# Skipped columns summed in halves over 64 items, clearing moved out of the space between two passes, energies ahead of projections

### What does this kernel compute?

```python
v = _split_heads(values @ Wv.T)          # values = keys = ctx_1024, (32, 1601, 128)
k = _split_heads(keys @ Wk.T)            # 16 heads of 8
q = _split_heads(query @ Wq.T)           # query = layernorm(x), (32, 64, 128)
energy = jnp.einsum('bhqd,bhkd->bhqk', q, k)
energy = jnp.where(mask == 0, jnp.float32(1e-20), energy)
attention = jax.nn.softmax(energy / jnp.sqrt(jnp.float32(HEAD_DIM)), axis=3)
out = jnp.einsum('bhqk,bhkd->bhqd', attention, v)
```

### What was edited?

It makes three edits. The 705 skipped columns of a batch are loaded and summed in two parts, 353 with one of the first 32 items and 352 with one of the items numbered 33 to 64 (from 0), into two columns that are added at the end; the first three loads are issued ahead of the wait for the worklist. The clearing of state and the filling of xs go to GpSimd at the kernel's start, the bias on x_all goes to GpSimd behind its first blocks of the second pass (which now wait for the split of the maxima), and four products for decay masks move on VectorE from ahead of the first pass to behind the split. In the first pass TensorE issues the energies of item i-1 ahead of the projections of item i. Left out below are declarations and changed bounds of loaded values.

```diff
--- before.py
+++ after.py
@@ -44,6 +44,10 @@
 SUMTRIPS = B // R
+HALF = (ACTKEYS + 1) // 2
+HALFTRIPS = SUMTRIPS + 1
+LASTHALF = 2 * HALFTRIPS
+LEAST = LASTHALF + 1
 ITEMS = B * WINDOWS + 4
...
@@ -324,33 +330,38 @@
 
+            for s in range(R):
+                sp.dma_start(hkA[s][:], ctxT[s, :, 0:HALF]).then_inc(s_hk[s], 16)
             sp.wait_ge(s_tab, 1)
-            n = sp.value_load(npairs[0:1, 0:1], min_val=SUMTRIPS + 2, max_val=B * WINDOWS // R + 1)
+            n = sp.value_load(npairs[0:1, 0:1], min_val=LEAST, max_val=B * WINDOWS // R + 1)
 
             def windows(t):
                 return [(ctxT[bass.ds(b, 1), :, bass.ds(k0, KW)].rearrange("a p n -> p (a n)"),
                          mask[bass.ds(b, 1), bass.ds(k0, KW)].rearrange("a n -> (a n)").partition_broadcast(P))
                         for b, k0 in zip(words(sp, BATCH_, R * t, B - 1), words(sp, START_, R * t, SK - KW))]
 
-            def headA(i):
-                return ctxT[bass.ds(i, 1), :, 0:ACTKEYS].rearrange("a p n -> p (a n)")
+            def headA(i, second):
+                lo, hi = (HALF, ACTKEYS) if second else (0, HALF)
+                return ctxT[bass.ds(i, 1), :, lo:hi].rearrange("a p n -> p (a n)")
 
             def headB(i):
                 return ctxT[bass.ds(i, 1), :, ACTKEYS:ACTKEYS + CHUNKS * KW].rearrange("a p (c n) -> p (a c) n", n=KW)
             for s, (cols, held_keys) in enumerate(windows(0)):
                 sp.dma_start(cw[s][:], cols).then_inc(s_cw[s], 16)
                 sp.dma_start(mk[s][:], held_keys).then_inc(s_mk[s], 16)
-            for s in range(R):
-                sp.dma_start(hkA[s][:], headA(s)).then_inc(s_hk[s], 16)
-            def fill_a(it, sums):
+            def fill_a(it, sums, second=False):
                 for s, (cols, held_keys) in enumerate(windows(it + 1)):
                     sp.wait_ge(s_v, R * it + 1 + s)
                     sp.dma_start(cw[s][:], cols).then_inc(s_cw[s], 16)
                     sp.wait_ge(s_kTm, R * it + 1 + s)
                     sp.dma_start(mk[s][:], held_keys).then_inc(s_mk[s], 16)
                     if s < sums:
-                        sp.wait_ge(s_sumA, R * it + 1 + s)
-                        sp.dma_start(hkA[s][:], headA(R * it + R + s)).then_inc(s_hk[s], 16)
+                        if second:
+                            sp.wait_ge(s_sumA, R * it + s)
+                            sp.dma_start(hkA[s][:, 0:ACTKEYS - HALF], headA(R * it + R + s - R * HALFTRIPS, True)).then_inc(s_hk[s], 16)
+                        else:
+                            sp.wait_ge(s_sumA, R * it + 1 + s)
+                            sp.dma_start(hkA[s][:], headA(R * it + R + s, False)).then_inc(s_hk[s], 16)
             with sp.Fori(0, SUMTRIPS - 1) as it:
@@ -359,7 +370,12 @@
                 sp.dma_start(dst[:], src).then_inc(s_wb, 16)
-            with sp.Fori(SUMTRIPS, n - 1) as it:
+            sp.wait_ge(s_sumA, B)
+            fill_a(HALFTRIPS - 1, R, True)
+            with sp.Fori(HALFTRIPS, LASTHALF - 2) as it:
+                fill_a(it, R, True)
+            fill_a(LASTHALF - 2, B - R * SUMTRIPS, True)
+            with sp.Fori(LASTHALF - 1, n - 1) as it:
                 fill_a(it, 0)
...
@@ -499,11 +515,14 @@
                 pool.memset(vb[s][:, KVC - KW:VPAD], 0.0).then_inc(s_init, 1)
+            pool.memset(state[:], 0.0).then_inc(s_init, 1)
+            pool.tensor_copy(xs[:, :, D:D + 1].rearrange("p t c -> p (t c)"), pair2[:]).then_inc(s_rows, 1)
+            pool.tensor_copy(xs[:, :, D + 2:D + 4], pair2[:].unsqueeze(2).to_broadcast([P, TILES, 2])).then_inc(s_rows, 1)
 
 
             pool.wait_ge(s_tab, 1)
             pool.wait_ge(s_qT, TOK // 512)
-            n = pool.value_load(npairs[0:1, 0:1], min_val=SUMTRIPS + 2, max_val=B * WINDOWS // R + 1)
+            n = pool.value_load(npairs[0:1, 0:1], min_val=LEAST, max_val=B * WINDOWS // R + 1)
 
@@ -519,9 +538,12 @@
             firsts = words(pool, BATCH_, 0, B - 1)
+            pool.wait_ge(s_split, 3)
             for s in range(R):
                 pool.wait_ge(s_E, R * n)
                 blocks_of(firsts[s], s).then_inc(s_q8b, 1)
+            pool.wait_ge(s_wb, 176)
+            pool.tensor_tensor(x_all[:], x_all[:], bo_s[:].unsqueeze(1).to_broadcast([P, TILES, P]), ALU.add).then_inc(s_rows, 1)
             with pool.Fori(0, n - 1) as it:
...
@@ -615,9 +637,9 @@
                 for s in range(R):
-                    keys_values(R * it + s, s, 16 * it + 16, peeled and it == 0 and s == 0)
                     if not (peeled and it == 0 and s == 0):
                         energy(R * it + s - 1, (s + 2) % R, not (peeled and R * it + s - 1 < R))
+                    keys_values(R * it + s, s, 16 * it + 16, peeled and it == 0 and s == 0)
             trip_a(0, True)
...
@@ -924,11 +946,14 @@
                     if s < sums:
-                        act.wait_ge(s_hk[s], 16 * it + 16)
+                        k = i - R * HALFTRIPS if second else i
+                        before = len(range(s, B, R)) - HALFTRIPS if second else 0
+                        width = ACTKEYS - HALF if second else HALF
+                        total = ws2[:, bass.ds(k, 1)] if second else ws[:, bass.ds(k, 1), 0:1].rearrange("p a c -> p (a c)")
+                        act.wait_ge(s_hk[s], 16 * it + 16 + 16 * before)
                         if not (first and s == 0):
-                            act.wait_ge(s_sumA, i)
-                        act.activation(hkjunk[:], hkA[s][:], ACT.Copy, accum_out=ws[:, bass.ds(i, 1), 0:1].rearrange("p a c -> p (a c)"))\
-                           .then_inc(s_sumA, 1)
+                            act.wait_ge(s_sumA, i - 1 if second else i)
+                        act.activation(hkjunk[:, 0:width], hkA[s][:, 0:width], ACT.Copy, accum_out=total).then_inc(s_sumA, 1)
                     if s == R - 1:
@@ -938,10 +963,13 @@
             values(SUMTRIPS, B - R * SUMTRIPS)
-            with act.Fori(SUMTRIPS + 1, n) as it:
+            with act.Fori(HALFTRIPS, LASTHALF - 1) as it:
+                values(it, R, second=True)
+            values(LASTHALF - 1, B - R * SUMTRIPS, second=True)
+            with act.Fori(LASTHALF, n) as it:
                 values(it, 0)
 
-            act.wait_ge(s_init, R + 2)
+            act.wait_ge(s_init, R + 3)
             for t in range(3):
...
@@ -1165,24 +1190,21 @@
             dve.tensor_copy(mt[:, 2], mres[1][:]).then_inc(s_split, 1)
-            v.step(dve.memset(state[:], 0.0))
-            dve.wait_ge(s_wb, 176)
-            v.step(dve.tensor_tensor(x_all[:], x_all[:], bo_s[:].unsqueeze(1).to_broadcast([P, TILES, P]), ALU.add))
-            v.link(dve.tensor_copy(xs[:, :, D:D + 1].rearrange("p t c -> p (t c)"), pair2[:]))
-            v.step(dve.tensor_copy(xs[:, :, D + 2:D + 4], pair2[:].unsqueeze(2).to_broadcast([P, TILES, 2])))
             dve.wait_ge(s_emx, 1)
             v.link(dve.tensor_tensor(esk[:], esk[:], flag[:].unsqueeze(1).to_broadcast([P, PAIRS, B]), ALU.mult))
             v.link(dve.tensor_tensor(nesk[:], esk[:], ind_s[:, :, SUMS].unsqueeze(1).to_broadcast([P, PAIRS, B]), ALU.mult))
+            dve.wait_ge(s_dcy, 3 + 2 * MH)
+            for q_, (m, pw_) in enumerate(((upD, powU), (up, powU), (loD, powL), (loO, powL))):
+                v.step(dve.tensor_tensor(m[:], shape2[:, q_, :].unsqueeze(1).to_broadcast([P, MH, S]), pw_[:], ALU.mult))
             mid = v.n
 
             def add(i, s, b, sums, arrived, first=False):
                 dve.wait_ge(s_pv, i + 1)
-                if not first:
-                    dve.wait_ge(s_add, i)
+                dve.wait_ge(s_add, i) if not first else dve.wait_ge(s_init, R + 2)
                 cell = state[:, bass.ds(b, 1), :, :].rearrange("p a j n -> p (a j n)")
                 dve.tensor_tensor(cell, cell, PVB[:, 0:2 * P], ALU.add).then_inc(s_add, 1)
                 if sums:
-                    dve.wait_ge(s_hk[s], arrived + 16 * len(range(s, B, R)))
+                    dve.wait_ge(s_hk[s], arrived + 32 * len(range(s, B, R)))
                     dve.tensor_reduce(ws[:, bass.ds(i, 1), 1:SUMS].rearrange("p a c -> p (a c)"), hkB[s][:], AX.X, ALU.add)\
@@ -1203,7 +1225,8 @@
             dve.wait_ge(s_sumB, B)
-            dve.wait_ge(s_sumA, B)
+            dve.wait_ge(s_sumA, 2 * B)
+            v.link(dve.tensor_tensor(ws[:, :, 0], ws[:, :, 0], ws2[:], ALU.add))
             v.link(dve.tensor_tensor(wprod[:], ws[:], ind_s[:, :, 0:SUMS], ALU.mult))
@@ -1235,6 +1258,8 @@
                 s = k % 2
+                if k == 0:
+                    dve.wait_ge(s_rows, 3)
                 dve.wait_ge(s_x1, k + 1)
```

More of the change, by code:

```diff
@@ L170, in build @@
             mk = [sb(f"mk{s}", [P, KW], I32, stack=st1) for s in range(R)]
-            hkA = [sb(f"hkA{s}", [P, ACTKEYS], stack=st1) for s in range(R)]
-            hkjunk = sb("hkjunk", [P, ACTKEYS], stack=st1)
+            hkA = [sb(f"hkA{s}", [P, HALF], stack=st1) for s in range(R)]
+            hkjunk = sb("hkjunk", [P, HALF], stack=st1)
```

(17 more changed lines are left out.)

### Where does the old version spend its time?

The page is one execution under the profiler, slowest core; times in us unless marked ns, Lnnn a source line. Parts: engine busy times, 40 slices in busy tenths (PEclk is TensorE's granted clock), DMA queues, the critical chain, the costliest instruction groups (busy, mean ns, idle before and its releaser), DMA issues.

```text
span 777.6 us, 23202 instructions
## 1 busy us (share of the span) xinstructions
PE 578.6 (74%) x7465; PEld 422.6 (54%) x7466; DVE 446.1 (57%) x1377; ACT 249.6 (32%) x619; POOL 268.2 (34%) x320
## 2 busy tenths in 40 slices
PE   1588877888479999999775949939849824787870
PEld 1276666777123333333664937838838724676760
DVE  4656666888855551111679588487497452343334
ACT  1555552222134444444023234124124102232320
POOL 5134434456534444443001204304404331333330
PEclk9778999999699999999996969759759656999995
DMA  4198886567257762222000000000000025787865
GB/s 107 22 262 244 245 268 122 133 128 176 53 164 222 228 193 63 62 61 52 1 1 1 5 1 3 28 4 3 30 0 4 30 57 155 239 254 220 267 194 162
DMA packets 86866, 86.74 MB, mean 112 GB/s; under 512 B 11520, under 2 KB 66816, under 8 KB 86800
## 3 DMA queue, kind: packets, MB, share of 16 engines
q1 hardware_dynamic: 66816, 60.35, 30.0%
q10 hardware_dynamic: 17712, 20.81, 8.2%
q0 software_dynamic: 2272, 4.72, 1.7%
HBM read 69.94 MB, written 15.70 MB: 110 GB/s over the span
## 4 chain that ended last, share of the span: by engine, by line
PE 45%; DVE 21%; DMA 15%; SPq 7%; issue 7%; ACTq 1%; DVEq 1%; ACT 1%; POOL 1%; POOLq 0%
PE bank L643 8%; PE bank L751 7%; DMA w_s<-in_W 5%; PE bank L787 5%; DVE mx L1127 4%; PE bank L654 4%; PE bank L637 3%; PE bank L612 3%; PE bank L851 2%; DMA cw<-in_ctxT 2%; DMA kb<-kvd 2%; PE bank L729 2%; DMA hkA<-in_ctxT 1%; PE bank L862 1%; PE bank L599 1%
## 5 line engine op out<-in xcount | busy, mean ns | idle before, releaser
L509 POOL TENSOR_TENSOR q<-qT,head 128x512 f32<-128x512 f32 x138 | 147.1, 1067 | 195.0 <-PE bank L643 89.3
L955 ACT ACTIVATE pT<-bank 128x1024 f32<-128x1024 f32 x69 | 70.6, 1023 | 95.6 <-PE bank L643 95.6
L1127 DVE TENSOR_REDUCE mx<-bank 128x8 f32<-128x1024 f32 x69 | 84.2, 1220 | 17.5 <-PE bank L612 16.4
L612 PE MATMUL bank<-kv,q 64*128 64x128 f32 x1104 | 85.5, 298 | 0.3 <-DVE kv L1123 0.3
L1183 DVE TENSOR_TENSOR state<-state,bank 128x256 f32 x69 | 29.1, 421 | 97.1 <-PE bank L654 96.2
L643 PE MATMUL bank<-q,kb 64*128 64x512 f32 x276 | 80.8, 662 | 3.1 <-DMA kb<-kvd 1.9
L612 PEld LDWEIGHTS bank<-kv,q 64*128 64x128 f32 x1104 | 71.8, 199 | 9.3 <-issue 2.0
L558 POOL DMA_INDIRECT pairs<-ys,dest x39 | 37.3, 957 | 78.1 <-DVE ys L1451 77.8
L546 POOL TENSOR_TENSOR a1T<-eye,mdT 128x256 f32<-128x256 f32 x16 | 13.0, 811 | 148.1 <-DVE mdl L1340 148.1
L851 PE MATMUL bank<-xT,w_s 128*128 128x128 f32 x312 | 46.3, 294 | 20.1 <-DMA w_s<-in_W 19.9
L599 PE MATMUL bank<-cw,wk 128*128 128x128 f32 x138 | 35.7, 343 | 32.7 <-DMA cw<-in_ctxT 22.2
(11 more groups left out here) (313 smaller groups left out, 1102.8 us busy)
## 6 DMA issues: line engine op xcount, KB each, us to landing
hkB<-in_ctxT SPq DMA_DIRECT2D x32, 384.0 KB, 3.3
hkA<-in_ctxT SPq DMA_DIRECT2D x32, 352.5 KB, 5.0
w_s<-in_W SPq DMA_DIRECT2D x39, 256.0 KB, 3.6
w_s<-in_W ACTq DMA_DIRECT2D x39, 256.0 KB, 3.7
kvd<-kv ACTq DMA_DIRECT2D x69, 132.0 KB, 3.6
vb<-kvd SPq DMA_DIRECT2D x69, 68.0 KB, 1.9
cw<-in_ctxT SPq DMA_DIRECT2D x69, 64.0 KB, 3.0
mk<-in_mask SPq DMA_DIRECT2D x69, 64.0 KB, 3.6
```

The costliest lines, as they stand in the source:

```text
L509: return pool.tensor_tensor(q8[s][:], qT[:, bass.ds(b * S, S)].unsqueeze(1).to_broadcast([P, PAIRS, S]), head8[:].unsqueeze(2).to_broadcas ...
L612: mm = pe.matmul(EB[s][:, half, p * P:p * P + P], q8[s][r, 2 * p:2 * p + 2, :], kv[s][r, 0:KW], start=True, stop=True)
L955: act.activation(pT[s][:].rearrange("k p n -> k (p n)"), EB[s].rearrange("k h n -> k (h n)"), ACT.Exp).then_inc(s_exp, 1)
L1127: dve.tensor_reduce(mx[s][:], EB[s].rearrange("p h (j k) -> p (h j) k", k=KW), AX.X, ALU.max, negate=True).then_inc(s_nb, 1)
```

### How long did it take before?

| | us |
|---|---|
| median of three runs | 778.95 |
| lowest and highest | 775.39 and 780.63 |
| the profiled execution | 779.31 |
| its span | 777.6 |
| first pass, from the first keys to the last maxima | 36.4 to 197.0 of the span |
| busy over the span | PE 74%, PEld 54%, DVE 57%, ACT 32%, POOL 34% |

### Did it help?

The edit cost 1.2% of the run time.

| | before | after |
|---|---|---|
| median, us | 777.17 (4 runs, 775.21 to 780.63) | 791.41 (4 runs, 786.7 to 799.58) |
| ratio to before | | 1.0115, 95% interval 1.0067 to 1.0163 |
| the profiled execution, us | 779.31 | 790.95 |
| its span, us | 777.6 | 789.2 |

One of the four runs of the changed kernel, 799.58 us, is a slow one, and the ratio is taken over fast runs alone. The kernel is slower by 1.2% by that ratio, whose interval lies wholly above 1, and by 14.2 us or 1.8% by the medians; the runs do not show why the two lie that far apart. The prediction had 778 us and a range up to 788.

The account below looks back on a forecast made before the run. SyncE's issuing was taken as the first pass's floor, with VectorE's clearing delaying the gap's first addition. 779 + 4 (pass: +6.5, about 2.5 absorbed) - 5.5 (gap) gave about 778 us, range 768 to 788.

Parts of the forecast that it names:

- the eleven later trips: First pass, SyncE: nine transfers or nearly per trip instead of six, about 7.05 us instead of 5.98, +11.5 us.
- strongest rival: First pass: issue floor plus new TensorE order adds half a microsecond to 22 trips, about 789 us; slower by over 1%: 0.22.
- The start: Before the first pass's trips: 1.5 us earlier, since the first skipped columns are already in.
- The absorbed 2.5 us: End of first pass: of +6.5 us, about 2.5 us absorbed because the issue queue had run ahead.
- The early trips: First pass, nine trips: halves cut bytes per transfer, about 7.3 us instead of 7.7, -3.5 us in all.
- waiting for late columns: First pass: energies put first no longer wait for late columns, but can't beat the issue floor; no separate size.
- The space between the passes: Gap before second pass: VectorE's clearing moved, so addition follows product, -4.5 us; about -1 us more from GpSimd; 5.5 together.
- The split of the maxima: Gap between passes: GpSimd stays off while the maxima are split, about -1 us.

### Why was the prediction wrong?

The prediction was 778 us, a loss of 4 us in the first pass paid by a gain of 5.5 us between the passes. Measured was 791.41 us against 777.17, ratio 1.0115 (1.0067 to 1.0163).

The main cause of the slowdown is the number of transfers that SyncE issues in a trip of three items. Loading the 705 skipped columns of a batch in halves doubles their transfers from 32 to 64, and so the later half of the first pass also carries nine transfers for three items instead of six. In the profile the eleven later trips (between the heads of trips 10 and 21 of SyncE's refills) grew from 5.98 to 7.23 us, +13.7 us. With ScalarE issuing the second halves, same bytes, they took 6.68 us; with the columns loaded whole again 6.58 us, and the kernel 784.83 us. With only TensorE's order put back they stayed at 7.16 us, and the kernel at 791.48. The chain of waits in the changed kernel from 150 to 170 us runs through SyncE's queue for nearly all of its length from 154.69 on:

```profile
154.69 0.33 SPq L361
155.13 0.09 SPq L355
155.32 0.33 SPq L355
...
157.16 0.67 SPq L283
157.95 0.78 SPq L283
158.84 0.09 SPq L355
159.03 0.33 SPq L355
```

Lines L355, L357 and L361 issue the loads of columns, mask and skipped columns, some 0.57 us apart. L283 reads three items' worklist entries into registers, twice a trip, and with it 2.6 us lie between the last issue of one trip and the first of the next (156.43 to 159.03). This much the prediction had said, with 7.05 us a trip and +11.5 us; the step was right and 2 us short.

The new order on TensorE (energies of an item ahead of the next item's projections) is a second limit under the first. In the later trips it costs nothing while SyncE issues nine transfers (7.16 us with the old order, 7.23 with the new). But it keeps them from coming back: with columns loaded whole and energies first they took 6.58 us, against 5.98 in the kernel before. The chain of waits there is a ring: the energies wait for VectorE's masked keys, the next projection stands behind the energies, and VectorE's next keys wait for that projection, 0.30 + 0.23 + 1.16 + 0.43 = 2.1 us an item, with nothing of it overlapped. So of the 13.7 us undoing the halves takes away only 7. The prediction had this order as its strongest rival, half a microsecond a trip on top of the issue in each of 22 trips, about 789 us. That this lies near the measured time is luck, as the later trips show no such addition and the early ones about 0.23 us.

Four steps of the prediction failed:

- The start. This is the step that failed in kind. The prediction had it 1.5 us earlier, since the first skipped columns come in ahead of the worklist. That part is there (the wait from the first window load to the first refill shrank from 6.65 to 5.20 us). But the prediction put the clearing of state, which GpSimd now does at the start, at nothing. It began at 13.24 and held VectorE's operation on 128x16 for 6.03 us instead of 0.17, on the path to the worklist; the first window load came 5.6 us later. The first refill stood 4.2 us later where 1.5 us earlier was forecast: 5.7 of the 13 us between forecast and measurement, the largest part. With the clearing moved to the head of the first pass that operation took 0.17 us, and the kernel 783.27 us. In eleven pieces of 0.68 us it still held VectorE for 6.64 us.

  The Trainium skill, "SBUF — State Buffer", section "Who interferes with whom", says that VectorE's tensor_scalar can take a mode that needs the port pair shared with GpSimd, and that "Whoever issues first gets the shared pair for the whole instruction; the other **fully blocks**". The trace agrees for one instruction, with 6.03 us, though it does not show the mode; for eleven in a row the block lasted past the first, to the end of the eleventh. The same section says that operations with two SBUF inputs collide only with a GpSimd instruction that reads SBUF. Here, too, the traces agree. Before the change VectorE's two-input operation nm at 197.05 took 0.42 us while GpSimd cleared mall until 197.67. After it, VectorE's products for the decay masks, with two inputs, met GpSimd's bias addition, which reads:

```profile
221.42 4.68 POOL L546 TENSOR_TENSOR x_all<-x_all,bo_s 128x2048 f32<-128x2048 f32 x1
221.66 4.71 DVE L1198 TENSOR_TENSOR up<-shape,powU 128x256 f32<-128x256 f32 x1
...
226.30 0.41 DVE L1198 TENSOR_TENSOR loD<-shape,powL 128x256 f32<-128x256 f32 x1
```

  The product took 4.71 us beside GpSimd and its twin 0.41 us after it. That one delayed nothing, as the first addition had to wait for its product until 229.51.

- The absorbed 2.5 us. The prediction let the end of the pass absorb part of the longer trips because SyncE's queue had run ahead. Nothing was absorbed: from the head of trip 21 to the last maximum it was 12.3 us before and 12.8 us after. This term is 3 us of the error.

- The early trips (the nine between the heads of trips 0 and 9). They were to fall from 7.7 to 7.3 us each by halved bytes, 3.5 us for nine; they fell from 7.61 to 7.55, 0.6 us for nine. The clock does not explain it: from 36 to 57 us the granted clock was 0.74 of full speed in the changed kernel and 0.71 before, and from 57 to 78 us 0.84 in both. With the old order the halves do bring the 7.3 us that was forecast, and the new order took it away: with the order put back alone the early trips took 7.32 us, and 7.33 with the clearing, the issuing and the order all put right, while the five profiled kernels with the new order lie between 7.51 and 7.68. The new order did free TensorE from waiting for late columns, as the prediction said (12.0 us of such waits from 43 to 112 us with the old order, hardly any with the new), but 12.9 us of waiting for VectorE's masked keys came in their place.

- The space between the passes. It was to give 5.5 us and gave 3.7 us (from the last maximum to the second addition into state, 21.5 us before, 17.8 after). The split of the maxima took 1.0 us less, as said. The rest is 2.7 us instead of 4.5: the six transfers of the split maxima landed later after their issue, median 5.8 us instead of 4.4. Why is open; it was not tried.

With the 2 us of the later trips these misses add up to nearly 16 us. Some 2.5 us that were gained elsewhere and not forecast, most of it in the second pass, leave the 13.

With the clearing moved, the second halves issued by ScalarE and the order put back together, the kernel took 777.97 us, ratio 1.0011 (0.9973 to 1.0049). So the three account for the loss. Each repair alone has an interval that overlaps the changed kernel's. In the profile of the kernel with all three the later trips are still 6.42 us, 4.8 us more than before for eleven, which spends what the early trips (2.6 us) and the space between the passes (2.4 us) give.

### What carries over to other kernels?

Count the transfers that one queue issues in a trip, with the register loads of its loop, before splitting any: halving a load halves the bytes of a transfer and doubles the issues, which is a loss where issue sets the pace (queue never waiting, evenly spaced issues). An idle GpSimd is not free room while VectorE has work of a kind that it blocks: look at what VectorE does in that stretch, and put long GpSimd work beside operations that the trace shows untouched. Before reordering the work of one engine, follow the ring of waits through the other engine until it closes, and add up its pieces.

### What did the runs show of the hardware that was not expected?

A VectorE tensor_scalar of 0.17 us, ready while GpSimd cleared SBUF, stood until the whole clearing was over: 6.03 us beside one instruction of 7.13 us, and 6.64 us beside eleven of 0.68 us each in a row. With the clearing moved away it took 0.17 us again. VectorE's batch-norm aggregations, which ran from 13.17 to 14.34 beside the first microsecond of the same clearing, took 1.17 us for sixteen, just as before the change.
